# First attention's input projections: one float32 product replaced by three float32r products of high and low parts

### What does this kernel compute?

```python
def _L0_attn_ref(x, W_Q, W_K, W_V, W_g_w, W_g_b, W_O, decay_log):   # H, DK = 8, 64
    q = _phi((x @ W_Q.T).reshape(b, t, H, DK))
    k = _phi((x @ W_K.T).reshape(b, t, H, DK))
    v = (x @ W_V.T).reshape(b, t, H, DK)
    ...                      # S = gamma*S + k v^T, z = gamma*z + k, out = (S q) / (z q)
    gate = jax.nn.sigmoid(x @ W_g_w.T + W_g_b).reshape(b, t, H, DK)
    y = (outputs * gate).reshape(b, t, H * DK)
    return y @ W_O.T

x = _layernorm(x + _L0_attn_ref(x, ...))
x = _layernorm(x + _L0_ffn_ref(x, ...))
x = _layernorm(x + _L1_attn_ref(x, ...))    # softmax attention, 16 heads of 16
x = _layernorm(x + _L1_ffn_ref(x, ...))
```

### Which lines change?

The four weight matrices are loaded into `w_raw` (a part of `r1`) and once, in the setup, VectorE makes of them `w_in` (float32r, the high part) and `w_in_low` (the rest). ScalarE's copy of the transposed input now writes float32r, and VectorE writes the rest into `x0T_low`, from PSUM, for each half and kd. TensorE makes each term of q, k, g and v from three float32r products instead of one float32 product, and waits for `x0_low` instead of `xt`. The bank of a transposed input is given back by VectorE instead of ScalarE.

```diff
-        w_in = sb("w_in", [P, 4, KD, H0 * DK])
+        w_in = sb("w_in_high", [P, 4, KD, H0 * DK], F32R)
+        w_in_low = sb("w_in_low", [P, 4, KD, H0 * DK], F32R)
...
-        x0T = r_b[:, 0:KD * HALF].rearrange("p (k n) -> p k n", k=KD)
+        r_b_at = nc.sbuf_base - 4 * KD * T
+        x0T = nc.alloc_sbuf_tensor_at("x0_high", [P, KD, HALF], F32R, offset=r_b_at)
+        x0T_low = nc.alloc_sbuf_tensor_at("x0_low_part", [P, KD, HALF], F32R, offset=r_b_at + 4 * KD * HALF)
...
+        w_raw = r1[:, 0:4096].rearrange("p (j k n) -> p j k n", j=4, k=KD)
...
-            if k in ("xt", "x1", "x2", "x3", "at"):
+            if k == "xt":
+                return "x0_low", 2 * key[1] + key[2] + 1
+            if k in ("x1", "x2", "x3", "at"):
...
             for j, n in enumerate(("wq", "wk", "wv", "wg")):
-                load(w_in[:, j], A[n].rearrange("(k p) n -> p k n", p=P))
+                load(w_raw[:, j], A[n].rearrange("(k p) n -> p k n", p=P))
...
             then(v.tensor_scalar(f_coef, tmp(5), 0.1, None, ALU.mult))
+            then(v.tensor_copy(w_in[:], w_raw))
+            then(v.tensor_tensor(w_in_low[:], w_raw, w_in[:].bitcast(F32), ALU.subtract))
...
-                    if k == "g":
+                    if k == "xt":
+                        _, h, kd = key
+                        (src,) = full(dve, b, key)
+                        dve.wait_ge(S["xt"], at(b, "xt", 2 * h + kd + 1))
+                        v.tensor_tensor(x0T_low[:, kd, :], src, x0T[:, kd, :].bitcast(F32), ALU.subtract).then_inc(S["x0_low"], 1)
+                    elif k == "g":
...
+            def three(pairs):
+
+                return [term for (a, a_low), (c, c_low) in pairs for term in ((a, c), (a_low, c), (a, c_low))]
...
-                        w = w_in[:, 3 if k == "g" else 2]
-                        product(bank[plan[key][0][0]], [(x0T[:, kd, t * P:(t + 1) * P], w[:, kd, :]) for kd in range(KD)])\
+                        j = 3 if k == "g" else 2
+                        ts = slice(t * P, (t + 1) * P)
+                        product(bank[plan[key][0][0]],
+                                three([((x0T[:, kd, ts], x0T_low[:, kd, ts]), (w_in[:, j, kd, :], w_in_low[:, j, kd, :])) for kd in range(KD)]))\
                             .then_inc(fills(key), 1)
                     elif k in ("q", "k"):
                         _, h, p = key
                         if p == 0:
-                            pe.wait_ge(S["xt"], at(b, "xt", 2 * h + 2))
-                        take(pe, b, key)
-                        w = w_in[:, 0 if k == "q" else 1]
-                        product(bank[plan[key][0][0]], [(w[:, kd, p * P:(p + 1) * P], x0T[:, kd, :]) for kd in range(KD)])\
+                            pe.wait_ge(S["x0_low"], at(b, "x0_low", 2 * h + 2))
+                        take(pe, b, key)
+                        j = 0 if k == "q" else 1
+                        ps_ = slice(p * P, (p + 1) * P)
+                        product(bank[plan[key][0][0]],
+                                three([((w_in[:, j, kd, ps_], w_in_low[:, j, kd, ps_]), (x0T[:, kd, :], x0T_low[:, kd, :])) for kd in range(KD)]))\
                             .then_inc(fills(key), 1)
```

More of the change, by code:

```diff
@@ L10 @@
 BF16 = mybir.dt.bfloat16
+F32R = mybir.dt.float32r
 ACT = mybir.ActivationFunctionType
@@ L290, in program @@
         per = {
-            "x_in0": 32, "x_in1": 32, "init": 2, "xt": 4, "gz": 8, "gate": 8, "vz": 8,
+            "x_in0": 32, "x_in1": 32, "init": 2, "xt": 4, "x0_low": 4, "gz": 8, "gate": 8, "vz": 8,
             "neg": 16, "er": 16, "phi": 16, "qs": 8, "kn": 8, "am": 32, "state": 28, "o_step": 32, "o_div": 16, "y": 16,
@@ L492, in program @@
         N_LOADS = 30
-        N_C_ACT, N_C_DVE = 18, 25
+        N_C_ACT, N_C_DVE = 18, 27
         back, ahead1, left = r4[:, 0:P], r4[:, P:2 * P], r4[:, 2 * P:2 * P + 1]
```

### What did one profiled run look like?

One profiled execution on the slowest core, in us unless ns is written; L12 is line 12 of the kernel. 1 busy time (PEld: TensorE's weight loads), 2 busy tenths in 40 slices (PEclk: granted clock), 3 DMA queues, 4 the chain that ended last, 5 costly groups with the idle time before them and its releaser, 6 DMA issues.

```text
span 7686.0 us, 116641 instructions
## 1 busy us (share of the span) xinstructions
PE 6975.0 (91%) x32960; PEld 3408.3 (44%) x32960; DVE 5291.2 (69%) x11353; ACT 3683.1 (48%) x4935; POOL 1174.7 (15%) x1680
## 2 busy tenths in 40 slices
PE   7798998989999899998999989999899998999988
PEld 5245263452634426354363543535435363452633
DVE  5757678576685757857578575775757767576674
ACT  3353635546354463544545445354454544536345
POOL 1012021120201202012020120201202011020211
PEclk9899999999999999999999999999999999999999
DMA  1101001010100101001010010100101001010010
GB/s 41 31 7 33 6 23 22 7 33 11 27 11 7 33 11 28 11 7 33 11 28 11 7 37 7 28 11 7 37 7 28 11 7 37 7 30 8 7 37 7
DMA packets 109212, 144.49 MB, mean 19 GB/s; under 512 B 25216, under 2 KB 61056, under 8 KB 108544
## 3 DMA queue, kind: packets, MB, share of 16 engines
q1 hardware_dynamic: 108544, 136.32, 8.6%
HBM read 86.43 MB, written 48.23 MB: 18 GB/s over the span
## 4 chain that ended last, share of the span: by engine, by line
PE 46%; issue 26%; DVE 14%; POOL 7%; ACT 5%; DMA 1%; DVEq 1%; SPq 0%; POOLq 0%; ACTq 0%
PE banks L1087 12%; PE bank L1269 11%; DVE neg L1003 8%; PE bank L1241 8%; PE bank L1087 6%; PE banks L1256 5%; POOL r L654 3%; ACT r L773 3%; PE banks L1094 2%; POOL ln_s L638 1%; PE bank L1301 1%; DVE ln_x L866 1%; POOL xs L643 1%; POOL xf L648 1%; POOL ln_s L636 1%
## 5 line engine op out<-in xcount | busy, mean ns | idle before, releaser
L1003 DVE TENSOR_REDUCE neg<-bank 128x1 f32<-128x512 f32 x4096 | 2608.3, 685 | 602.0 <-PE bank L1241 591.2
L773 ACT ACTIVATE r<-banks 128x1024 f32<-128x1024 f32 x2048 | 2017.9, 1026 | 1169.7 <-PE banks L1256 1164.8
L1241 PE MATMUL bank<-k_stack,q_stack 96*128 96x512 bf16 x3072 | 1119.8, 393 | 288.3 <-DVE neg L1003 106.9
L1269 PE MATMUL bank<-r,v_aug 128*32 128x512 f32 x8192 | 1084.4, 604 | 15.4 <-ACT r L773 15.4
L1256 PE MATMUL banks<-q_stack,k_stack 99*128 99x512 bf16 x3072 | 909.4, 386 | 50.5 <-ACT r L773 38.2
L1241 PEld LDWEIGHTS bank<-k_stack,q_stack 96*128 96x128 bf16 x3072 | 271.6, 97 | 1368.2 <-DVE neg L1003 1148.6
L636 POOL TENSOR_TENSOR ln_s<-ln_s,cols 128x1 f32<-128x1 f32 x512 | 130.1, 254 | 4403.8 <-DVE ln_s L872 4403.8
L1087 PE MATMUL bank<-r 128*128 128x130 f32 (+1 forms) x3072 | 570.6, 312 | 13.2 <-DVE r L921 12.3
L1288 PE MATMUL banks<-r_a,w_f 128*128 128x512 f32 x1024 | 530.5, 623 | 29.9 <-DVE r L1050 29.5
L1301 PE MATMUL bank<-w_f,r 128*128 128x256 f32 x2048 | 520.4, 379 | 12.6 <-ACT r L688 12.6
L1087 PE MATMUL banks<-r_b,w_in 128*128 128x512 f32 x1024 | 490.6, 624 | 16.8 <-ACT r_b L700 11.9
(11 more groups left out here) (148 smaller groups left out, 8778.6 us busy)
## 6 DMA issues: line engine op xcount, KB each, us to landing
q_stack<-q_scratch SPq DMA_DIRECT2D x288, 128.0 KB, 6.9
q_scratch<-r SPq DMA_DIRECT2D x16, 1536.0 KB, 8.2
xs<-x SPq DMA_DIRECT2D x64, 256.0 KB, 2.8
out<-xf SPq DMA_DIRECT2D x32, 512.0 KB, 3.0
k_stack<-k_scratch SPq DMA_DIRECT2D x96, 128.0 KB, 5.6
r<-q_scratch SPq DMA_DIRECT2D x96, 128.0 KB, 11.4
k_scratch<-r SPq DMA_DIRECT2D x16, 384.0 KB, 4.2
q_stack<-m_parts SPq DMA_DIRECT2D x144, 8.0 KB, 1.9
```

The source lines that it names most:

```text
L773: a(probs[:, 4 * (c % 2) + h, :], ps03[:, lo:lo + 2, :].rearrange("p a n -> p (a n)"), ACT.Exp, scale=1.0 / HD ** 0.5).then_inc(S["p"], 1)
L1003: v.tensor_reduce(neg2[:, n, j:j + 1], src, AX.X, ALU.max, negate=True).then_inc(S["mx"], 1)
L1241: mm(bank[plan[key][0][0]], q_buf[g % 3][0:96, h, t * P:(t + 1) * P], k_stack[0:96, g, j * HALF:(j + 1) * HALF], start=True, stop=True).th ...
L1269: last = mm(bank[6 + j][32 * h:32 * h + 32, :], v_aug[:, c, g, :], probs[:, 4 * (c % 2) + h, j * HALF:(j + 1) * HALF], start=(c == 0), sto ...
```

### How fast was the old version?

| | |
|---|---|
| time, median of 3 | 7684.63 us (7682.11 to 7687.14) |
| span of the profiled execution | 7686.0 us |
| PE busy (matmuls) | 6975.0 us, 91% |
| PEld busy (weight loads, beside PE) | 3408.3 us, 44% |
| DVE (VectorE) busy | 5291.2 us, 69% |
| ACT (ScalarE) busy | 3683.1 us, 48% |
| POOL (GpSimd) busy | 1174.7 us, 15% |
| L1087 MATMUL banks<-r_b,w_in, 128x512 f32, x1024 | 490.6 us busy |
| L1087 MATMUL banks<-w_in,r_b, 128x512 f32, x1024 | 464.9 us busy |
| mean granted TensorE clock | 0.979 |

### Did it help?

The kernel needs nearly the same time, 0.44% more.

The changed kernel took 7719.88 us (median of 4, 7716.88 to 7725.10) against 7685.89 us (median of 4) of the kernel before on the same chip: a ratio of 1.0044, 95% interval 1.0033 to 1.0056, so 34 us slower. 7610 us, within 7550 to 7660, had been forecast.

A forecast was written before the change was run, and what follows sets the result against it. TensorE was taken to bound the middle of a half's projections, VectorE the start and end; 16 turns x 5.2 = 83 us gained and 8 us setup gave 7684.6 - 83 + 8 = 7610 us, range 7550 to 7660.

The forecast's parts named there:

- a term of 0.86 us becomes 0.64 to 0.66 us: Projections on TensorE: three float32r products replace one float32 product; each two-term product gets about 0.42 us shorter.
- the first group gains nothing and may lose 0.4 us: Start of a turn: VectorE makes the low part ahead of its normalisation, so no gain and up to 0.4 us lost.
- Seven products of the first half gain 0.42 us each, nine of the second: Middle projections of a turn: gains of 2.8 us and 3.7 us, less 0.6 us taken back by VectorE's normalisations.
- The low part costs up to 0.3 us in the recurrence: Recurrence of each turn: making the input's low part loses up to 0.3 us.
- At the end of a half VectorE's chain sets the recurrence's start: From the filling of the last q on, VectorE's chain sets the recurrence's start, so only products between count.
- The setup adds 8 us: Setup: two added passes of 4096 elements, at most 11 us, estimated 8.
- 0.86 us more for each of 512 products: Rival for the projections: float32r streams at 0.43 us, a term costs 1.29 us, about 8110 us; chance of slower 0.12.
- The forecast sum for a turn: Whole turn: middle products' gains less losses at the start and in the recurrence leave 5.2 us gained.

### Why was the prediction wrong?

The change made the kernel 34 us slower, where 75 us of gain were forecast. **The main cause is that TensorE now waits for the input's low part, which VectorE makes late:** the first product of a turn stands 7.35 us behind the first transpose instead of 2.27. With the low part alone added to the old float32 products the kernel took 7784.82 us, 100 us more than before; with the float32r products and their setup but no low part it took 7617.30 us, 67 us less. The two sum to +33 us. (Times by turns below are means of the 2nd to the 15th of 16.)

1. *float32r streams 512 columns in about 0.22 us with its weight load hidden, so a term of 0.86 us becomes 0.64 to 0.66 us.* Right in kind, a little off in size. At the full clock the changed kernel's instructions follow each other at 0.23 us, and three make 0.70 us:

```profile
509.11 0.39 PE L1101 MATMUL banks<-w_in_low,x_high 128*128 128x512 f32 x1
509.34 0.40 PE L1101 MATMUL banks<-w_in_high,x_high 128*128 128x512 f32 x1
509.58 0.40 PE L1101 MATMUL banks<-w_in_high,x_low_part 128*128 128x512 f32 x1
509.82 0.39 PE L1101 MATMUL banks<-w_in_low,x_high 128*128 128x512 f32 x1
```

The Trainium skill, "TensorE: Matmul & The Clock Gate", section "Back-to-back issue gap", gives N / 2.4 + 2.5 ns as the gap of an isolated warm matmul, which would be 216 ns for 512 columns. The float32r instructions here follow each other at 0.23 us, so a term costs some 0.05 us more than by that rule.

2. *VectorE is held by a normalisation of 4.48 us, TensorE waits 1.41 us for it, and the low part stands ahead of it: the first group gains nothing and may lose 0.4 us.* **This is the step that failed.** It looked at what the low part does to VectorE's work behind it, and not at what TensorE waits for. The transposed input came from ScalarE, which was free. Now it comes from VectorE. In the second turn VectorE is still at the last sequence's normalisations, and the first product follows the first transpose by 5.3 us instead of 1.9. In the later turns VectorE is through with them after 2.1 to 3.1 us, and then stands idle for 3.4 to 3.8 us where its loop branches back; the low parts begin 5.7 to 6.6 us behind the first transpose. Both could be read from the kernel before: in the second turn VectorE's statistics and normalisations ran on until 496.5 us while TensorE had begun the products at 494.25 us, and its idle time at the loop's end was there in each later turn, where it cost nothing. Measured loss by kn (k's transposes) of the first group: 3.6 us a turn instead of 0.4. The premise was also read from one turn that is not typical: in the kernel before, the normalisation took 4.48 us and TensorE waited 1.41 us in the second turn only; in the fourteen behind it this normalisation took 1.65 to 2.05 us, and TensorE had no such wait before the first kn. Why VectorE stands idle at its loop's end stays open; the profile names nothing that it waits for.

3. *Nothing was said of the clock.* A second, smaller omission. Between the first product and kn of the first group the half clock (0.50, 1.2 GHz) cost 1.66 us a turn before and costs 2.48 us now, 0.8 us more, with float32r instructions at 0.43 us each. With four matmuls added in TensorE's idle time the products ran at 1.00 and the kernel took 7684.43 us, 35 us less than the changed kernel, about 2 us a turn. This is what the half clock costs there in all; most of it the kernel before lost too.

4. *Seven products of the first half gain 0.42 us each, nine of the second.* Mis-sized. A group of four products gained 0.64 us in the first half and not 1.7, since the next q waits four places back in the ring of banks, for k's output, and that stands behind 2.8 us of q's work on VectorE. In the kernel before VectorE had the same order, hidden behind TensorE's 7.30 us for a group. With the 1.39 us of decay multiplications moved behind k's output, a group fell from 6.66 to 6.04 us and the kernel to 7675.80 us, 44 us less than the changed kernel.

5. *The low part costs up to 0.3 us in the recurrence.* It costs 1.0 us: TensorE's output transposes take a bank that held the transposed input, which VectorE now gives back behind its subtraction, and TensorE stands idle for 0.89 us there in every turn but the first (0.82 us). With the low part alone added, the loss was the same 1.0 us.

6. *At the end of a half VectorE's chain sets the recurrence's start.* The starts agree with it: between the third group's kn and the recurrence nothing was won, and 0.3 us were lost in each half.

7. *The setup adds 8 us.* Right: 2.29 us for the high part and 4.43 us for the low one, and 7.6 us at the first transpose.

Two sums are slightly off and change nothing: seven and nine products at 0.42 us make 2.9 and 3.8 us, not 2.8 and 3.7, and 0.86 us more for each of 512 products makes about 8125 us, not 8110.

The forecast sum for a turn was -5.2 us; by starts of the same instructions it was +1.5 us in the mean: +3.6 at the start, +1.0 in the recurrence, and about 3.1 gained elsewhere. Elsewhere the cheaper products won what point 4 leaves of them; what they were made to wait for decided the sign. In the first turn, which has no work left over from a sequence before, the change won 2.9 us.

### What carries over to other kernels?

Before moving an input's preparation to another engine, look at how far that engine lags behind the consumer at that point of the trace, not at how long the new operation takes: 1.3 us of VectorE's work, added to the old products, cost 5.7 us a turn at a sequence's start. Idle time counts as lag too, also one that has cost nothing so far, as VectorE's 3.4 to 3.8 us at its loop's end. Read several turns of a loop: the first one here had neither that idle time nor the half clock. Filling an idle time of TensorE with work that nobody reads gave back 35 us and is a cheap way to measure what the half clock costs behind it; how much of that a change has brought shows only beside the clock of the kernel before. And when a matmul stage is made faster, follow each PSUM bank around its ring: the consumer's order within a group, harmless before, becomes the limit.

### What did the runs show of the hardware?

- A float32r matmul of 128x512 follows the one before at 0.23 us at the full clock and at 0.43 us at the half clock. The second is 512 columns at 1.2 GHz (427 ns); the first is some 0.02 us over 512 columns at 2.4 GHz (213 ns). Why only the first has a surplus stays open; no run was made for it.
- At the start of the second turn the idle stretches of the kernel before (1.58, 0.83 and 1.41 us) left the clock at 1.00; during the one of 4.22 us in the changed kernel it fell to 0.50. With the low part added to float32 products it was 0.60 in the 5.80 us behind an idle stretch of 4.15 us, and without the low part 0.62 in the 4.47 us behind one of 2.69 us. In the fourteen turns behind, idle stretches of 2.5 to 3.5 us ahead of the transposes went with 0.50 for 3.4 to 10.2 us, in the kernel before already.
- VectorE stands idle for 3.4 to 3.8 us where its loop branches back (in the fifth turn of the changed kernel the branch is at 1927.87 us and its next instruction at 1931.25 us), in both kernels, and without a releaser in the profile.
- A VectorE normalisation of 128x256, 0.38 to 0.41 us elsewhere, took 4.48 us (496.96 to 501.44 us) beside GpSimd's clearing of buffers of 128x4096 and 128x1040 (496.87 to 501.29 us) in the second turn of the kernel before, and 4.09 us in that of the changed kernel. In later turns, where it began later in the clearing or only a little of it was left, it took 1.65 to 2.05 us before and 0.53 to 0.92 us after. The Trainium skill, "GPSIMD Engine Reference", section "Key points", says that GpSimd shares its SBUF interfaces with VectorE, with contention for VectorE's 2-port modes and for instructions with two SBUF inputs; the trace agrees in that VectorE is slowed: 4.48 us against 0.38. The changed kernel's two subtractions for the low part, which read PSUM, took their usual 1.29 us though GpSimd's clearing had begun in their midst.
- VectorE's cast of 128x4096 to float32r took 2.29 us, the subtraction of the same size with two inputs 4.43 us.
